# Experts on 39 blocks of 128 routed slots, with the rows stationary and the weights moving

**Profile.** How to read it: one execution, slowest core, us unless ns; L and a number is a source line. 1 busy time by engine, 2 the same in 40 slices (tenths; PEclk the granted TensorE clock), 3 DMA queues, 4 the chain that set the end, 5 groups by cost and what they waited for, 6 DMA issues and landing times. The chain is left out here.

```text
span 6367.5 us, 46676 instructions; the slowest of 8 cores (6276.8 to 6367.5 us)
## 1 busy us (share of the span) xinstructions
PE 3983.9 (63%) x18664; PEld 1799.0 (28%) x18664; DVE 1639.6 (26%) x1555; ACT 892.3 (14%) x1036; POOL 447.1 (7%) x467
## 2 busy tenths in 40 slices
PE   3437667777767677777789999922332333320899
PEld 3413223333222233332334444411111111110344
DVE  5521111111111111111100045544444444441211
ACT  2200000000000000000011122212222222220000
POOL 0000000000000000000000000011111111110000
PEclk6559888889888999998899999955555555555999
DMA  1132444444443433344443256521110110117343
GB/s 61 47 45 25 49 55 55 55 55 55 52 75 45 54 47 40 45 51 54 70 88 76 60 71 78 65 45 23 40 41 23 40 41 21 42 28 144 93 133 112
DMA packets 589060, 366.06 MB, mean 57 GB/s; under 512 B 487328, under 2 KB 553248, under 8 KB 580528
## 3 DMA queue, kind: packets, MB, share of 16 engines
q0 software_dynamic: 381952, 189.92, 24.4%
q1 hardware_dynamic: 206896, 173.14, 9.8%
HBM read 475.27 MB, written 76.32 MB: 87 GB/s over the span
## 5 line engine op out<-in xcount | busy, mean ns | idle before, releaser
L420 PE MATMUL psumAll<-xnTb,wupb 128*128 128x512 bf16 x4096 | 977.3, 402 | 488.2 <-DMA wupb<-wupT 487.2
L437 PE MATMUL psumAll<-wd,h 128*128 128x512 bf16 x4096 | 981.7, 399 | 282.2 <-DVE acc L474 256.5
L420 PEld LDWEIGHTS psumAll<-xnTb,wupb 128*128 128x128 bf16 x4096 | 414.6, 102 | 1048.2 <-issue 627.8
L437 PEld LDWEIGHTS psumAll<-wd,h 128*128 128x128 bf16 x4096 | 402.7, 101 | 843.0 <-issue 439.8
L1306 PE MATMUL psumAll<-wo,ygc 128*128 128x512 bf16 x2048 | 444.9, 381 | 143.8 <-DVE wo L1280 143.8
L451 ACT ACTIVATE h<-psumAll,bupc_s 128x512 bf16<-128x512 f32 x256 | 176.0, 687 | 2505.7 <-PE psumAll L420 2505.7
L474 DVE SCALAR_TENSOR_TENSOR acc<-psumAll,acc 128x2048 bf16<-128x2048 f32 x112 | 256.6, 2291 | 888.5 <-PE psumAll L437 888.5
L586 PE MATMUL psumAll<-xnTb,wx 128*128 128x512 bf16 x2176 | 469.8, 379 | 0.9 <-ACT z L614 0.9
L572 PE MATMUL psumAll<-wz,xnTb 128*128 128x512 bf16 x2048 | 444.3, 380 | 22.0 <-DMA wz<-winT 22.0
L461 DVE TENSOR_TENSOR h<-h,srow 128x1024 bf16<-128x1024 bf16 x128 | 88.6, 692 | 1362.4 <-ACT h L451 1362.4
L647 DVE SCALAR_TENSOR_TENSOR cacc<-psumAll,convw_s,cacc 128x2047 f32<-128x2047 f32 (+2 forms) x102 | 239.5, 2348 | 704.5 <-ACT cacc L618 697.4
(11 more groups left out here) (147 smaller groups left out, 2851.9 us busy)
## 6 DMA issues: line engine op xcount, KB each, us to landing
wupb<-wupT POOLq DMA_DIRECT2D x128, 512.0 KB, 9.3
wd<-wdT POOLq DMA_DIRECT2D x16, 4096.0 KB, 32.0
wx<-winT POOLq DMA_DIRECT2D x34, 512.0 KB, 7.8
xt<-x SPq DMA_DIRECT2D x16, 1024.0 KB, 4.8
wz<-winT POOLq DMA_DIRECT2D x8, 2048.0 KB, 16.4
zs<-z SPq DMA_DIRECT2D x128, 128.0 KB, 1.9
xts<-xt SPq DMA_DIRECT2D x32, 512.0 KB, 4.0
zc<-zs SPq DMA_DIRECT2D x16, 1024.0 KB, 5.6
```

The source lines that it names most:

```text
L420: m = e.matmul(pb[c][:, :], wb[:, k], self.xnT[:, k, t0:t0 + 512], start=(k == 0), stop=(k == KT - 1))
L437: m = e.matmul(pb[2 + dsl][:, :], h16[:, j * HT + lt * 128:j * HT + (lt + 1) * 128], wd[:, j, dsl * 512:(dsl + 1) * 512], start=(ei != 0 a ...
```

**Starting point.**

| | before |
|---|---|
| time, median of 3 runs | 6351.52 us (6333.95 to 6416.56) |
| span of the profiled execution | 6367.5 us (cores 6276.8 to 6367.5) |
| PE busy | 3983.9 us (63%) |
| DVE busy | 1639.6 us (26%) |
| ACT busy | 892.3 us (14%) |
| POOL busy | 447.1 us (7%) |
| DMA moved | 366.06 MB, mean 57 GB/s |

**Reference program.**

```python
x = L0_attn_hidden_states                       # (8, 2048, 2048), one batch entry per core
xn = _layernorm(x, axis=-1)
x = x + _L0_attn_ref(xn, ...) + _L0_ffn_ref(xn, ...)

def _L0_attn_ref(hidden_states, in_proj_w, ...):    # a state-space mixer
    zxbcdt = hidden_states @ in_proj_w.T            # z 4096, xBC 4352, dt 64 columns
    z, xBC, dt = jnp.split(zxbcdt, [I, I + (I + 2 * N)], axis=-1)
    ...                                             # conv, scan, norm, gate by silu(z)
    return y @ out_proj_w.T

def _L0_ffn_ref(x, Wg1, Wg2, Wup, bup, Wdown, bdown):   # E = 8, K = 2, HE = 1024, D = 2048
    logits = jnp.tanh(xt @ Wg1.T) @ Wg2.T
    _, top_idx = jax.lax.top_k(logits, K)
    top_scores = softmax(top_logits)
    scores = jnp.zeros_like(logits).at[rows, top_idx].set(top_scores)
    up = jnp.einsum('td,ehd->teh', xt, Wup) + bup
    down = jnp.einsum('teh,eoh->teo', silu(up), Wdown) + bdown
    return jnp.einsum('te,teo->to', scores, down)
```

**Patch.**

- phase0 becomes phase1. Statistics come from `bn_stats`; the tiles are pipelined one ahead; the gate and dt columns go through one 80-column matmul; two of the eight 512-column slices of z (`zgroup`) are computed here and leave phaseA. The normalized rows are also stored to DRAM (`xnr`).
- phaseR is new. It routes all 16 tiles in one set of VectorE operations: the two best experts, each row's two slots in a list sorted by expert and padded to blocks of 128, the expert of each of 39 blocks, and the scores. 32 scatters write the row numbers by slot; the list is read back (`tki`). `wi` holds, for each of 78 stages (39 up, 39 down), the rows of the weight table, or rows out of bounds where the expert is that of the stage before.
- phaseF runs 39 up blocks, then 39 down blocks. A block's 128 rows are gathered from DRAM, transposed, and are the stationary operand; weights in `wbuf`, two halves of 2 MB in bf16 (4 MB f32 in DRAM), are the moving one. Each half has one buffer; its indirect load is issued in every stage, and rows out of bounds are skipped. Hidden values go through DRAM transposed (`ht`), results unscaled to `ys`.
- phaseD gathers the two result rows of each row from `ys`, adds them scaled by their weights, and adds the down bias with a matmul over the scores.

The diff, cut to its core:

```diff
+NBLK = (2 * T + EXP * 127) // 128
+NST = 2 * NBLK
+WROW = KT * HE
+FAR = 1e6
...
+            def zgroup(t, j):
+                n = 2 * t + j
+                e.wait_ge(s_wz[j], 16)
+                e.wait_ge(s_evh, 2 * t + 2)
+                if n >= 3:
+                    e.wait_ge(s_z, n - 2)
                 for k in range(KT):
...
+                    m = e.matmul(pb[4 + n % 3][:, :], self.xnT[:, k, t * 128:(t + 1) * 128],
+                                 wz[j][:, k * 512:(k + 1) * 512],
+                                 start=(k == 0), stop=(k == KT - 1))
+                m.then_inc(s_zm, 1)
+
+            def small(t):
+                e.wait_ge(s_evl, 2 * t + 2)
+                if t >= 1:
+                    e.wait_ge(s_sme, t)
+                for k in range(KT):
+                    e.matmul(pb[7][:, 0:80], self.xnT[:, k, t * 128:(t + 1) * 128],
+                             wsmv[:, k, :], start=(k == 0), stop=False)
+                for k in range(KT):
+                    m = e.matmul(pb[7][:, 64:72], loT[t % 2][:, k * 128:(k + 1) * 128],
+                                 wsmv[:, k, 64:72], start=False, stop=(k == KT - 1))
+                m.then_inc(s_sm, 1)
+
...
+            e.dma_start(stri, self.stri_h).then_inc(s_c2, 16)
+            e.wait_ge(s_z, 16)
+            e.wait_ge(s_d, d(0, "sli"))
+            last = e.alloc_register("last_slot")
+            e.reg_mov(last, NBLK * 128 - 1)
+            for q in range(2):
+                for t in range(NTT):
+                    n = q * NTT + t
+                    e.indirect_dma_start(
+                        self.tok_h.rearrange("b (c o) -> (b c) o", o=1),
+                        bass.IndirectOffsetOnAxis(self.sli[:, n:n + 1], 0),
+                        cst[:, C_TOK + t:C_TOK + t + 1], None,
+                        bounds_check=last, oob_is_err=False).then_inc(s_sc, 16)
+
...
+            e.tensor_tensor(chg[:, 1:NST], key[:, 1:NST], key[:, 0:NST - 1],
+                            ALU.not_equal).then_inc(s_d, 1)
+            w("chg")
+            e.tensor_scalar(nchg, chg, -FAR, FAR, ALU.mult, ALU.add).then_inc(s_d, 1)
+            w("nchg")
+            e.scalar_tensor_tensor(ix, key, 128.0, nchg, ALU.mult, ALU.add).then_inc(s_d, 1)
+            w("ix")
+            e.tensor_scalar(self.wi[:, :], ix, cst[:, C_PIX:C_PIX + 1], None, ALU.add
+                            ).then_inc(s_d, 1)
...
+        wbuf = [self.sb(f"wbuf{h}", [128, WROW // 2], BF16, st) for h in range(2)]
+        xg = [self.sb(f"xg{b}", [128, D], BF16, st) for b in range(3)]
+        xT = [self.sb(f"xT{b}", [128, D], BF16, st) for b in range(2)]
+        h16 = [self.sb(f"h16_{b}", [128, HE], BF16, st) for b in range(2)]
+        hT = [self.sb(f"hT{b}", [128, HE], BF16, st) for b in range(2)]
+        hd = [self.sb(f"hd{b}", [128, HE], BF16, st) for b in range(3)]
+        yst = [self.sb(f"yst{b}", [128, D], BF16, st) for b in range(2)]
...
+            e.reg_mov(last, T - 1)
+
+            def rows(b):
+                if b >= 3:
+                    e.wait_ge(s_t, 2 * (b - 2))
+                e.indirect_dma_start(xg[b % 3][:, :], None, self.xnr_h,
+                                     bass.IndirectOffsetOnAxis(self.tki[:, b:b + 1], 0),
+                                     bounds_check=last, oob_is_err=False
+                                     ).then_inc(s_xg[b % 3], 16)
+
+            def weights(s, h):
+                if 1 <= s <= NBLK:
+                    e.wait_ge(s_um, 2 * (s - 1) + h + 1)
+                elif s > NBLK:
+                    e.wait_ge(s_dm, 4 * (s - 1 - NBLK) + 2 * h + 2)
+                e.indirect_dma_start(wbuf[h][:, :], None,
+                                     self.wtab_h[h],
+                                     bass.IndirectOffsetOnAxis(self.wi[:, s:s + 1], 0),
+                                     bounds_check=last, oob_is_err=False
+                                     ).then_inc(s_wl[h], 16)
+
+            rows(0)
+            weights(0, 0)
+            weights(0, 1)
+            rows(1)
+            for s in range(1, NST):
+                if s + 1 < NBLK:
+                    rows(s + 1)
+                for h in range(2):
+                    weights(s, h)
...
+            def rowsT(b):
+                e.wait_ge(s_xg[b % 3], 16 * (b // 3 + 1))
+                for j in range(2):
+                    if b >= 1:
+                        e.wait_ge(s_te, 2 * (b - 1) + j + 1)
+                    pv = pb[j][:, :].bitcast(BF16)
+                    for k in range(8):
+                        c = 8 * j + k
+                        m = e.transpose(pv[:, k * 128:(k + 1) * 128],
+                                        xg[b % 3][:, c * 128:(c + 1) * 128], self.id16[:, :])
+                    m.then_inc(s_t, 1)
+
+            def up(b):
+                e.wait_ge(s_te, 2 * b + 2)
+                for h in range(2):
+                    n = 2 * b + h
+                    if n >= 4:
+                        e.wait_ge(s_si, n - 3)
+                    bank = pb[2 + n % 4]
+                    e.wait_ge(s_wl[h], 16 * (b + 1))
+                    e.matmul(bank[:, :], self.eqT[:, b * 128:(b + 1) * 128],
+                             self.bup[:, h * 512:(h + 1) * 512], start=True, stop=False)
+                    for k in range(KT):
+                        m = e.matmul(bank[:, :], xT[b % 2][:, k * 128:(k + 1) * 128],
+                                     wbuf[h][:, k * 512:(k + 1) * 512],
+                                     start=False, stop=(k == KT - 1))
+                    m.then_inc(s_um, 1)
+
+            def hidT(b):
+                e.wait_ge(s_si, 2 * b + 2)
+                if b >= 2:
+                    e.wait_ge(s_he, b - 1)
+                pv = pb[6 + b % 2][:, :].bitcast(BF16)
+                for k in range(8):
+                    m = e.transpose(pv[:, k * 128:(k + 1) * 128],
+                                    h16[b % 2][:, k * 128:(k + 1) * 128], self.id16[:, :])
+                m.then_inc(s_h, 1)
+
+            rowsT(0)
+            for b in range(NBLK):
+                if b + 1 < NBLK:
+                    rowsT(b + 1)
+                up(b)
+                if b >= 1:
+                    hidT(b - 1)
+            hidT(NBLK - 1)
+            for b in range(NBLK):
+                e.wait_ge(s_hd[b % 3], 16 * (b // 3 + 1))
+                for u in range(4):
+                    n = 4 * b + u
+                    if u % 2 == 0:
+                        e.wait_ge(s_wl[u // 2], 16 * (NBLK + b + 1))
+                    if n < 4:
+                        e.wait_ge(s_si, 2 * NBLK)
+                    else:
+                        e.wait_ge(s_de, n - 3)
+                    for j in range(8):
+                        c = j * 1024 + (u % 2) * 512
+                        m = e.matmul(pb[2 + n % 4][:, :], hd[b % 3][:, j * 128:(j + 1) * 128],
+                                     wbuf[u // 2][:, c:c + 512],
+                                     start=(j == 0), stop=(j == 7))
+                    m.then_inc(s_dm, 1)
...
+            for b in range(NBLK):
+                for u in range(4):
+                    n = 4 * b + u
+                    e.wait_ge(s_dm, n + 1)
+                    if b >= 2:
+                        e.wait_ge(s_ys[b % 2], 16 * (b // 2))
+                    e.activation(yst[b % 2][:, u * 512:(u + 1) * 512], pb[2 + n % 4][:, :],
+                                 AF.Copy).then_inc(s_de, 1)
...
+                b = tt % 2
+                if tt >= 2:
+                    e.wait_ge(s_oev, ev(tt - 2, "yb"))
+                e.indirect_dma_start(ya[b][:, :], None, self.ys_h,
+                                     bass.IndirectOffsetOnAxis(self.sli[:, tt:tt + 1], 0),
+                                     bounds_check=last, oob_is_err=False
+                                     ).then_inc(s_ya[b], 16)
+                e.indirect_dma_start(yb[b][:, :], None, self.ys_h,
+                                     bass.IndirectOffsetOnAxis(
+                                         self.sli[:, NTT + tt:NTT + tt + 1], 0),
+                                     bounds_check=last, oob_is_err=False
+                                     ).then_inc(s_yb[b], 16)
...
+                e.wait_ge(s_ya[b], 16 * (tt // 2 + 1))
                 e.wait_ge(s_oev, ev(tt, "e3"))
-                e.tensor_tensor(o_t[b][:, :], o_t[b][:, :], f_t[b][:, :],
-                                ALU.add).then_inc(s_oev, 1)
+                e.scalar_tensor_tensor(o_t[b][:, :], ya[b][:, :], self.wts[:, tt:tt + 1],
+                                       o_t[b][:, :], ALU.mult, ALU.add).then_inc(s_oev, 1)
+                e.wait_ge(s_yb[b], 16 * (tt // 2 + 1))
+                e.wait_ge(s_oev, ev(tt, "ya"))
+                e.scalar_tensor_tensor(o_t[b][:, :], yb[b][:, :],
+                                       self.wts[:, NTT + tt:NTT + tt + 1],
+                                       o_t[b][:, :], ALU.mult, ALU.add).then_inc(s_oev, 1)
 
...
```

(299 more changed lines are left out.)

578 lines of the change are left out of this document (262 added, 316 removed).

**Outcome.** The edit saved 28.8% of the run time.

The changed kernel took 4537.59 us (median of 3, 4523.18 to 4640.59) against 6351.52 us. The prediction was 4650 us, range 4430 to 4960 us. Some executions of any kernel here run several per cent slower, with a lower granted TensorE clock on four of the eight cores; the ratio of the others is 0.7115, 95% interval 0.6997 to 0.7233.

The account below looks back on a forecast made before the run. The prediction took the expert stage to carry the change: fewer matmuls, no accumulation, but exposed weight loading. Sum: 6351 - 1560 (experts) - 40 (first stage) - 123 (z, dt) + 20 (last stage) = 4650 us, range 4430 to 4960 us.

Parts of the forecast that it names:

- 1220 was forecast: Expert stage: 2782 us before, forecast at about 1220 us with routing, 1560 us less.
- The term for the work of TensorE: Expert stage: about 600 us matmuls, 100 us for 936 transposes, 20 us bias, 60 us matmuls at a low clock.
- The term for waits: Expert stage, exposed loading: 370 us at changes of expert, 35 us first load, perhaps 40 us for refills that skip.
- 16 changes of expert: Expert stage: two 16.4 us loads in a row, 8 to 10 us hidden; 23 us each, 370 us.
- Skipped refills: Expert stage: a small transfer took 4.3 us, half a down block covers 3.9; perhaps 40 us over all blocks.
- First stage and routing: First stage from 405 to about 290 us with a quarter of the z projection, plus 75 us routing: 40 us less.
- z to dt: z stage: 512 matmuls fewer, 111 us, and 12 us of dt given up.
- the output projection: Last stage: 64 bias matmuls and a longer tail add 20 us.
- The case for slower: Expert stage: every refill costs 20 us, 78 passes 3120 us, about 6580 us in all; slower by over 2%: 0.02.

**Why the prediction was right.**

**The main cause: fewer matmuls, with the weights left in place.** The change cuts the expert stage's matmuls of 512 columns from 8192 to 2496, and the stage from 2788 to 1074.5 us; that is 1713 of the 1831 us between the two profiled spans. With the new order and the dense number of blocks (128 passes in place of 39, the same 16 loads of an expert) the stage took 2629 us in the median of the cores, against 2744 us before and 1047 us after. The order alone is worth 115 us (with the waits for skipped refills that it brings), the number 1582 us. The second half of the cause is the skip: with every refill reading its 2 MB, the stage took 2185 us and the kernel 5774.0 us, bound by DMA engines that were 99 to 100% busy.

**The stage came out at 1075 us where 1220 was forecast; two terms were too large.** The term for the work of TensorE was 600 for matmuls, 100 for transposes, 20 for bias and 60 for slow matmuls, 780 us in all; the profile shows 711. The 936 transposes took 66.6 us, 0.071 us each in a stage with a mean granted clock of 0.83; the 100 us had been taken down from the 0.155 us each of the first stage before, where it was 0.61. The matmuls took 633.5 us, slow ones included, where 660 were forecast, and the bias 32.9 where it was 20; the groups overlap a little, so their sum is above 711. The term for waits was 370 for 16 changes of expert, 35 for the first load and 40 for skipped refills, 445 us; the trace has 360: 249 at changes of expert, 53 for skipped refills, 32.5 at the start and 26.1 at the turn from up to down. So the changes were the part that was too large. 14 of them stop TensorE, not 16: the first load of either pass falls into the wait at its start. And one change stops it for 14.5 to 20.7 us, 17.8 in the mean (12.40 + 6.73, for one), not 23: the second load landed 27 to 31 us after the first was issued, where twice 16.4 us had been counted, and in that example 12 us of work lay over the two, where it was to be 8 to 10. With the loads at the changes taken out, the stage fell by 315 us, 22.5 us for each, slow matmuls included.

**Skipped refills, forecast at 40 us over all blocks, cost somewhat more.** In the down pass a block of 8.46 us without a change holds 1.4 us of waiting, 53 us in all; in the up pass, where transposes lie between the halves, there is next to none (0.4 us). Not issuing them at all took 65 us off the stage. A refill that skips its rows landed about 3 us from its issue (a median of 2.9 us in the run in which 152 of 156 skip).

**The rest went as forecast.** First stage and routing 363.5 us (365 forecast: 296 and 67.5, of which the 32 scatters hold GpSimd for 41); z to dt 121 us less (123 forecast); the output projection 25 us more (20 forecast). The scan stage, for which no change was forecast, took 20 us more in the profiled execution. Loaded again, the same kernel took 4670.4 us, 110 us more of it in the scan stage of two cores. That this lies nearer to 4650 us than the first result is luck: the forecast had nothing for that stage. The case for slower, in which each refill costs 20 us whether or not it skips, did not come about; with nothing skipped a half costs 13.7 us, and even then the kernel, at 5774.0 us, is faster than before.

**What to carry to other kernels.**

Routing pays by the number of matmuls it removes, so size it by the period of one block, and then look for what must be reloaded: here a change of expert costs 22.5 us, and a skipped refill 1.4 us a block where too little work covers it. One buffer per half is cheap while most refills skip; even so, the loads at a change and the skipped refills are worth 380 of the 1075 us of the stage, for with both left out it took 694 us. How much of that a second buffer would hide was not tried. Judge a change by its stage when other stages vary from run to run.

**What the runs showed of the hardware.**

Neighbouring cores (0 and 1, 2 and 3, 4 and 5, 6 and 7) take longer for the scan stage when they are in step. Over the eight profiled executions, before and after included, there are 32 such pairs. Each core's times are counted from its own first instruction; that neighbours start together is assumed, not shown. In 12 pairs the two cores began the stage 3.5 to 9.8 us apart, and all 24 of those cores took 1705 to 1732 us for it; in 20 they began 10.8 us or more apart (26.9 to 29.5 before, 14.2 to 22.1 after), and all 40 took 1583 to 1623 us. Cores that are not neighbours don't show it: in the changed kernel cores 1 and 2 began it 1.0 us apart and took 1593 and 1594 us. What grows are waits for stores to DRAM. In the changed kernel loaded again, core 4 (7.8 us from its neighbour) and then core 2 (12.7 us from its own), by the groups of ScalarE, where the wait for the stores `ygt<-ygs` is 320.1 and 209.0 us:

```profile
L1384 ACT ACTIVATE ygs<-psumAll 128x1024 bf16<-128x1024 bf16 x64 | 65.5, 1023 | 419.8 <-DMA ygt<-ygs 320.1 <-PE psumAll L1303 99.7
...
L1384 ACT ACTIVATE ygs<-psumAll 128x1024 bf16<-128x1024 bf16 x64 | 65.5, 1023 | 308.8 <-DMA ygt<-ygs 209.0 <-PE psumAll L1303 99.7
```

and four such stores of 256 KB by the queue's timeline, on core 4 and then on core 2:

```profile
3018.15 25.02 SPq L1109 DMA_DIRECT2D ygt<-ygs  x4
...
3026.18 17.34 SPq L1109 DMA_DIRECT2D ygt<-ygs  x4
```

Where the loads at a change of expert and the skipped refills were both taken out, all pairs were in step, both times; with the loads alone taken out, two of four were. That loads which come at other times on each core put neighbours out of step is a guess from this, and what put cores 4 and 5 of the changed kernel in step when it was loaded again is open. A delay of one core of each pair was not tried, so this is a correlation, if a clean one. The Trainium skill, "HBM Reference", section "Specifications (TRN2)", says that the two cores of a domain share its bandwidth. The stage moves a mean of only 34 GB/s on core 4 of the changed kernel, so a shared bandwidth could tell in bursts at most, and no run here separates it from another shared path.
